# First slot's roots, layer 0's weight loads, and which engines compute the head's states

**Profiler page.** One profiled execution on the slowest core, in us unless ns is written; L12 is line 12 of the kernel. 1 busy time (PEld: TensorE's weight loads), 2 busy tenths in 40 slices (PEclk: granted clock), 3 DMA queues, 4 the chain that ended last, 5 costly groups with the idle time before them and its releaser, 6 DMA issues.

```text
span 1134.6 us, 31051 instructions; the slowest of 8 cores (1122.7 to 1134.6 us)
## 1 busy us (share of the span) xinstructions
PE 897.5 (79%) x12953; PEld 586.8 (52%) x12953; DVE 565.4 (50%) x1059; ACT 634.5 (56%) x1122; POOL 496.8 (44%) x738
## 2 busy tenths in 40 slices
PE   5238978887897889788988897889788496986847
PEld 2015656765676667667766773333111154555723
DVE  4355547754665665457645652222200376356257
ACT  2236657655655676566656766879887152641230
POOL 3884458753576743587534442222310251430020
PEclk9556589987998999899988996999889555555558
DMA  5276888787767797877677844434430200000000
GB/s 162 59 153 118 189 160 150 129 156 161 163 139 138 125 167 165 174 135 158 128 147 135 149 121 109 124 105 121 119 84 24 69 1 1 1 1 1 1 0 10
DMA packets 216128, 120.58 MB, mean 106 GB/s; under 512 B 183395, under 2 KB 184723, under 8 KB 215989
## 3 DMA queue, kind: packets, MB, share of 16 engines
q1 hardware_dynamic: 215989, 118.60, 50.7%
HBM read 61.52 MB, written 10.89 MB: 64 GB/s over the span
## 4 chain that ended last, share of the span: by engine, by line
PE 36%; ACT 17%; DMA 12%; DVE 12%; issue 9%; POOL 8%; SPq 6%; ACTq 0%; DVEq 0%; POOLq 0%
PE bank L203 13%; ACT dev L739 5%; DMA rows<-hidden 4%; DVE dev L891 4%; DMA scale<-rstd_dram 4%; ACT rows L798 4%; PE bank L1325 3%; PE bank L629 3%; POOL hidden L1106 3%; DMA rstd_dram<-rstd 2%; PE bank L616 2%; ACT squares L728 2%; SPq L345 2%; DVE half_inv L873 2%; PE bank L493 2%
## 5 line engine op out<-in xcount | busy, mean ns | idle before, releaser
L1106 POOL TENSOR_TENSOR hidden<-dev,hidden 128x512 f16<-128x512 f32 x160 | 188.9, 1181 | 339.9 <-ACT hidden L745 339.9
L739 ACT ACTIVATE dev<-dev,shift,gain 128x512 f32<-128x512 f32 x160 | 130.8, 817 | 189.8 <-DVE dev L891 188.7
L883 DVE TENSOR_SCALAR dev<-bank,bias 128x512 f32<-128x512 f32 x160 | 119.5, 747 | 188.3 <-PE bank L203 187.8
L891 DVE TENSOR_TENSOR dev<-dev,scale 128x512 f32<-128x512 f32 x160 | 134.0, 838 | 105.2 <-DMA scale<-rstd_dram 104.5
L728 ACT ACTIVATE squares<-dev 128x512 f32<-128x512 f32 x160 | 99.6, 622 | 56.3 <-DVE dev L883 55.9
L493 PE MATMUL bank<-squares,mean_sel 128*32 128x64 f32 x2560 | 76.7, 244 | 55.6 <-ACT squares L728 53.1
L203 PE MATMUL bank<-fwd_y,rows 128*128 128x52 f16 x1536 | 105.1, 229 | 18.7 <-DMA rows<-hidden 16.1
L203 PE MATMUL bank<-inv_y,half_inv 104*128 104x256 f16 x768 | 116.1, 292 | 0.0
L203 PEld LDWEIGHTS bank<-inv_y,half_inv 104*128 104x128 f16 x768 | 98.2, 148 | 33.9 <-issue 9.9
L203 PE MATMUL bank<-hidden,conv_w 128*128 128x512 f16 x384 | 115.6, 414 | 0.0
L203 PEld LDWEIGHTS bank<-fwd_y,rows 128*128 128x128 f16 x1536 | 99.8, 168 | 24.1 <-DMA rows<-hidden 16.1
(11 more groups left out here) (268 smaller groups left out, 1475.5 us busy)
## 6 DMA issues: line engine op xcount, KB each, us to landing
scale<-rstd_dram SPq DMA_DIRECT2D x160, 256.0 KB, 4.0
mix_w<-in_mix_w SPq DMA_DIRECT2D x16, 624.0 KB, 6.2
mix_w<-hidden SPq DMA_DIRECT2D x132, 64.0 KB, 2.0
rstd_dram<-rstd SPq DMA_DIRECT2D x160, 32.0 KB
spec_dram<-stage SPq DMA_DIRECT2D x32, 156.0 KB, 3.5
mixed<-spec_dram SPq DMA_DIRECT2D x16, 312.0 KB, 3.3
variants<-hidden SPq DMA_DIRECT2D x60, 64.0 KB, 2.0
rows<-hidden SPq DMA_TRANSPOSE x128, 4.5
```

The costliest lines, as they stand in the source:

```text
L739: act.activation(chunk, chunk, ACT.Gelu if 1 <= P < LAYERS else ACT.Identity, bias=shift[:, P:P + 1], scale=gain[:, P:P + 1]).then_inc(s[" ...
L883: dve.tensor_scalar(dev_chunk(g, t), conv_bank(g, t)[:], 1 / W_SCALE, bias[:, P:P + 1], ALU.mult, ALU.add).then_inc(s["dev_ready"], 1)
L891: dve.tensor_tensor(d, d, scale[n % SCALES][:], ALU.mult).then_inc(s["normed"], 1)
L1106: pool.tensor_tensor(state[:, QCOLS + t * CHUNK:QCOLS + (t + 1) * CHUNK], dev_chunk(g, t), state[:, t * CHUNK:(t + 1) * CHUNK], ALU.subtra ...
```

**Starting point.**

| what | value |
|---|---|
| median of 3 runs | 1132.67 us (1131.45 to 1137.55) |
| the profiled execution | 1136.76 us; span of its slowest core 1134.6 us |
| busy, share of the span | TensorE 79%, ScalarE 56%, VectorE 50%, GpSimd 44% |
| first piece of layer 0's spectral weights lands | 24.2 us |
| from 40 to 60 us | GpSimd busy 16.7 of 20 us, TensorE 8.1 at half clock (0.50); the same from 60 to 80 us, 16.8 and 8.1 |
| from 770 to 800 us | TensorE busy 26.2 of 30 us at clock 1.00, ScalarE 25.5, GpSimd 11.2, VectorE 8.7 |
| from 850 to 870 us | TensorE busy 19.7 of 20 us, ScalarE 19.0 |

**Reference program.**

```python
h = layer_norm(x @ fc0_w + fc0_b, ln0_g, ln0_b)              # [16, 64, 64, 32] on each core
for i in range(4):
    x1 = spectral_conv(h, w1[i], w2[i])                      # rfft2, 2 x 12 x 12 modes mixed, irfft2
    x2 = einsum("bchw,oc->bohw", h, conv_w[i]) + conv_b[i]
    h = layer_norm(x1 + x2, ln_g[i], ln_b[i])
    if i < 3: h = gelu(h)
h = gelu(h @ fc1_w + fc1_b); h = gelu(h @ fc2_w + fc2_b)     # the head
tokens = (h @ fc3_w + fc3_b)[..., 0]
# then one class token, and four small attention / expert blocks on 65 tokens an image
```

**Patch.** The roots of slot 0's second half are taken at the end of iteration -1 instead of behind the first state of iteration 0. `fc0_w` gets its own semaphore and is loaded first. Of layer 0's four weight pieces, piece 0 is loaded ahead of the second block of x and the late constants, and pieces 1 to 3 within iteration 0; they are centred in iterations -1 (one), 0 (two) and 1 (one) instead of two in each of -1 and 0. From iteration 17 on (`HEAD_FROM`), the last layer's states (gain and shift) and the squares are computed on VectorE and the rounding to float16 on GpSimd; in the iterations before, they stay on ScalarE.

```diff
@@ -217,6 +217,7 @@
              "h_high h_ready rows_in fy_done fy_high fy_taken "
              "fw_done fw_act fw_dve mix_done mix_act mix_low bias_ps "
              "fc1_done fc1_act fc2_done fc2_act fc3_done logit_taken tok_turned tok_ready")
+    names += " fc0_in"
     s = {n: sem(n) for n in names.split()}
     stacked_in = [sem(f"stacked_in{n}") for n in range(STACKS)]
     scale_in = [sem(f"scale_in{n}") for n in range(SCALES)]
@@ -230,7 +231,8 @@
     stage_out = stage[:].rearrange("p (f r c) -> p r f c", f=KY // 4, r=2)
 
 
-    loads = {"first_in": [(sign[:], "sign"), (raw["fc0_w"], "fc0_w"), (center[:], "center"), (bias_in[:], "bias_in")],
+    loads = {"fc0_in": [(raw["fc0_w"], "fc0_w")],
+             "first_in": [(sign[:], "sign"), (center[:], "center"), (bias_in[:], "bias_in")],
              "norm_in": [(mean_sel[:], "mean_sel"), (ident[:], "ident"),
                          (gain[:], "gain"), (shift[:], "shift")],
              "late_in": [(fwd_y[:], "fwd_y"), (fwd_w[:], "fwd_w"), (to_real[:], "to_real"),
@@ -302,9 +304,13 @@
     MODES_AT, TOKENS_AT = 3, 3
     WEIGHTS_AT = {1: 0, 2: 1}
     CENTER_AT = ((), (0, 1, 2), (3, 4, 5), (6,))
+
+    X_AT, FIRST_WEIGHTS_AT = 3, {(0, 1): 1, (0, 3): 2, (0, 5): 3}
+    FIRST_CENTER_AT = {1: (0, 1, 2), 2: (3, 4, 5), 4: (6,)}
     STACK_AT = {2: (0, 3), 4: (1, 0), 5: (1, 1), 7: (1, 2)}
 
     PAIRS = NCH * WQ // 2
+    HEAD_FROM = FORWARD + 1
 
 
     CONV_STEPS, LATE_STEPS = 5, 7
@@ -407,18 +413,17 @@
                                  hidden[i][q * CH:(q + 1) * CH, e * QCOLS + k * UNIT:e * QCOLS + (k + 1) * UNIT]
                                  ).then_inc(stacked_in[n % STACKS], 16)
 
+        for t, name in loads["fc0_in"]:
+            sp.dma_start(t, io[name]).then_inc(s["fc0_in"], 16)
         load_x(0)
         for group in ("first_in", "norm_in"):
             for t, name in loads[group]:
                 sp.dma_start(t, io[name]).then_inc(s[group], 16)
+        load_weights(0, 0)
         load_x(1)
         for t, name in loads["late_in"]:
             sp.dma_start(t, io[name]).then_inc(s["late_in"], 16)
-        for piece in range(WEIGHT_PIECES):
-            load_weights(0, piece)
         for g in range(-1, SLOTS):
-            if g + 3 < nq:
-                load_x(g + 3)
             if g == FORWARD + 1:
                 stack(0, EARLY_UNITS)
             for t in range(NCH):
@@ -428,6 +433,10 @@
                         store_rstd(of, half)
                 if 0 <= NCH * g + t + AHEAD < NCH * SLOTS:
                     load_scale(NCH * g + t + AHEAD)
+                if t == X_AT and g + 3 < nq:
+                    load_x(g + 3)
+                if (g, t) in FIRST_WEIGHTS_AT:
+                    load_weights(0, FIRST_WEIGHTS_AT[g, t])
                 if t == 0 and has_forward(g - 1):
                     turn(g - 1, T_FILLS - 1)
                 if t == MODES_AT and has_forward(g - 2):
@@ -502,7 +511,7 @@
                 pe.wait_ge(s["x_split"], g + 1)
             if 8 * g + t >= 2:
 
-                pe.wait_ge(s["dev_ready"], 8 * g + t - (1 if t == 0 or g <= FORWARD + 1 else 0))
+                pe.wait_ge(s["dev_ready"], 8 * g + t - (1 if g <= FORWARD + 1 or (g, t) == (FORWARD + 2, 0) else 0))
             if P == 0:
                 product(conv_bank(g, t)[:],
                         lambda e: fc0_w[:, (e * NCH + t) * 128:(e * NCH + t + 1) * 128],
@@ -817,13 +826,13 @@
             for t in range(NCH):
                 for f in first_takes(g, t):
                     half_high(g + 2, f)
-                if g >= 0:
+                if 0 <= g < HEAD_FROM:
                     gelu(g, t)
                 if t in TAKE_Y_AT and has_forward(g - 1):
                     spec_y_high(g - 1, TAKE_Y_AT[t][0])
-                if g >= 0:
+                if 0 <= g < HEAD_FROM:
                     high_h(g, t)
-                if following:
+                if following and g < HEAD_FROM:
                     square(g + 1, t)
                 if has_forward(g - 2) and not has_last_modes(g - 2) and t == 2:
                     take_mix(g - 2, 0)
@@ -890,6 +899,26 @@
             d = dev_chunk(g, t)
             dve.tensor_tensor(d, d, scale[n % SCALES][:], ALU.mult).then_inc(s["normed"], 1)
 
+        def last_state(g, t):
+
+            dve.wait_ge(s["normed"], 8 * g + t + 1)
+            if (g, t) == (HEAD_FROM, 0):
+
+                dve.wait_ge(s["gelu_done"], 8 * g)
+            chunk = dev_chunk(g, t)
+            dve.tensor_scalar(chunk, chunk, gain[:, LAYERS:LAYERS + 1], shift[:, LAYERS:LAYERS + 1],
+                              ALU.mult, ALU.add).then_inc(s["gelu_done"], 1)
+
+        def late_square(g, t):
+
+            dve.wait_ge(s["dev_ready"], 8 * g + t + 1)
+            if (g, t) == (HEAD_FROM + 1, 0):
+
+                dve.wait_ge(s["square_ready"], 8 * g)
+            dve.wait_ge(s["var_added"], 8 * g + t + 1 - SQ)
+            dve.tensor_tensor(squares[:, (t % SQ) * CHUNK:(t % SQ + 1) * CHUNK], dev_chunk(g, t), dev_chunk(g, t),
+                              ALU.mult).then_inc(s["square_ready"], 1)
+
         def spec_y_low(g, f):
             dve.wait_ge(s["fy_high"], A_FILLS * g + f + 1)
             dve.tensor_tensor(spec_y_view(1, f), turn_ps[f % 2][:, 0:8 * 2 * SK].rearrange(
@@ -989,7 +1018,7 @@
                 dve.scalar_tensor_tensor(out=fc1_w[low, :], in0=raw["fc1_w"][low, :], scalar=W_SCALE,
                                          in1=fc1_w[low, :], op0=ALU.mult, op1=ALU.subtract
                                          ).then_inc(s["late_step"], 1)
-        dve.wait_ge(s["first_in"], n_loads["first_in"])
+        dve.wait_ge(s["fc0_in"], n_loads["fc0_in"])
         for k in range(3):
             fold_step("fc0_w", "early_step", 0, k)
         dve.wait_ge(s["early_step"], 3)
@@ -1016,8 +1045,12 @@
                     normalize(g, t)
                 if following:
                     deviation(g + 1, t)
-                if t % HALF_NCH == 0:
+                if g >= HEAD_FROM:
+                    last_state(g, t)
+                if t % HALF_NCH == 0 and (g, t) != (0, 0):
                     root_ops(g, t, range(2))
+                if following and g >= HEAD_FROM:
+                    late_square(g + 1, t)
                 if t in TAKE_Y_AT and has_forward(g - 1):
                     spec_y_low(g - 1, TAKE_Y_AT[t][0])
                 if has_forward(g - 2) and not has_last_modes(g - 2) and t == 2:
@@ -1041,6 +1074,8 @@
                         take_logits(g - FORWARD - 2)
                     if t == 1 and g > FORWARD + 1:
                         take_tokens(g - FORWARD - 2)
+            if g == -1:
+                root_ops(0, 0, range(2))
             if has_forward(g - 1) and has_last_modes(g - 1):
                 for b in range(len(MIX_BANKS)):
                     mix_low(g - 1, b)
@@ -1101,8 +1136,11 @@
                                    ).then_inc(s["centered"], 1)
 
         def low_h(g, t):
+            state = hidden[g % nq]
+            if g >= HEAD_FROM:
+                pool.wait_ge(s["gelu_done"], 8 * g + t + 1)
+                pool.tensor_copy(state[:, t * CHUNK:(t + 1) * CHUNK], dev_chunk(g, t)).then_inc(s["h_high"], 1)
             pool.wait_ge(s["h_high"], 8 * g + t + 1)
-            state = hidden[g % nq]
             pool.tensor_tensor(state[:, QCOLS + t * CHUNK:QCOLS + (t + 1) * CHUNK],
                                dev_chunk(g, t),
                                state[:, t * CHUNK:(t + 1) * CHUNK], ALU.subtract
@@ -1128,15 +1166,23 @@
             for t in range(NCH):
                 if g >= 0:
                     low_h(g, t)
-                if t % HALF_NCH == 0:
+                if t % HALF_NCH == 0 and (g, t) != (0, 0):
                     of, half = (g, 1) if t == 0 else (g + 1, 0)
                     if 0 <= of < SLOTS:
                         root_rest(of, half)
-                if layer < LAYERS and quad < 2:
-
-                    piece, step = divmod(t, HALF_NCH)
+                piece, step = divmod(t, HALF_NCH)
+                if 0 < layer < LAYERS and quad < 2:
                     for part in CENTER_AT[step]:
                         center_weights(layer, 2 * quad + piece, part)
+                if g == -1 and t in FIRST_CENTER_AT:
+
+                    for part in FIRST_CENTER_AT[t]:
+                        center_weights(0, 0, part)
+                if 0 <= g <= 1 and 2 * g + piece + 1 < WEIGHT_PIECES:
+                    for part in CENTER_AT[step]:
+                        center_weights(0, 2 * g + piece + 1, part)
+            if g == -1:
+                root_rest(0, 1)
             if g + 3 < nq:
                 split_x(g + 3)
```

**Forecast.** The prediction took GpSimd's wait for the first weight piece to bound the start and a full ScalarE the head, with TensorE next: 1132.7 - 12 (start) - 15 (head) = 1106 us, between 1096 and 1118 us.

**Effect.** New time over old: 0.9866, so faster.

The changed kernel took 1120.4 us (median of 4 runs, 1118.4 to 1122.4) against 1132.4 us before; the ratio is 0.9866, 95% interval 0.9833 to 0.9898. That is 12.0 us by the medians and 15.2 us by the ratio. The forecast was 1106 us, with 1118 us as the upper end: the ratio puts the changed kernel at 1117.5 us, just inside it, and the median of its runs lies 2.4 us above it.

What follows compares the result with a forecast made beforehand.

Steps and rivals of the forecast that it cites:

- the one without convolutions: Head, third of the three slots' iterations: without ScalarE's states, rounding and squares it gains 6 to 7 us.
- The start: Start: first normalisation from 42.1 to near 34 us, fifth from 59.4 to near 46 us; counted as 12 us.
- the late piece: Start: weight piece 1, now asked for late, may hold GpSimd for 1 to 2 us.
- the fifth chunk's 13 us: Start: second root no longer behind the first state, stored during chunks 0 to 3; fifth normalisation 13 us earlier.
- The head: Head: states, rounding and squares leave full ScalarE; 4 us for each of two slots, 6 to 7 for the third: 15 us.
- TensorE is then the next limit: Head, iterations with convolutions: after ScalarE's relief TensorE, busy 42 us of 48, sets an estimated 44 us with its waits.
- The iteration before it: Head, one of the two slots forecast to go from 48 to 44 us: 4 us gained.
- The strongest way to end slower: Head: TensorE at half clock stretches two slots by some 15 us each, start gives nothing: about 1145 us; slower 0.02.

**Why the forecast had the direction and the start right, and the head too large.**

The measured gain has two causes of much the same size. With the head put back and only the start changed the kernel was 10.5 us faster (ratio 0.9907, 0.9884 to 0.9930); with the start put back and only the head changed, 7.3 us (0.9936, 0.9894 to 0.9978). The intervals overlap, and in the trace of the changed kernel the start had brought 8.2 us when slot 17's first root was stored, and the head 9.8 us from slot 17's second root on. At the start the main cause is that GpSimd no longer waits 8.8 us for the first weight piece before it can take the first root. In the head it is that two of the three iterations, the first and the one without convolutions, got 4.5 and 5.1 us shorter without ScalarE's states, rounding and squares.

**The start, forecast 12 us, was right in size.** The forecast said that GpSimd held the path by waiting for the first weight piece, that the first normalisation would come near 34 us and the fifth near 46 us, and that the late piece would hold GpSimd 1 to 2 us. On the slowest core they came at 33.2 and 45.7 us, and GpSimd waited 1.6 us for piece 1. The interval of the 10.5 us timed, 7.9 to 13.1 us, holds the 12 us. One mechanism was not in the forecast, which credited the moved second root with the fifth chunk's 13 us: alone that root brought nothing (ratio 0.9994). GpSimd had it ready 4.6 us earlier, but SyncE, in its own order, was waiting 8.0 us for GpSimd to split an x block, and sent the root off 3.8 us after it was ready. The loads and centring of the weights moved alone brought 6.5 us, and all together 10.5.

**The head, forecast 15 us, failed in one step:** ScalarE was said to be full and to set the 48 us of the iteration with convolutions beside the head, so that with its work gone "TensorE is then the next limit: busy 26.2 of 30 us, or 42 us of 48, and with its waits I estimate 44 us". That iteration took 48.4 us before and 48.8 us after (medians over the cores), although states, rounding and squares, 16.7 us of ScalarE's work, had left it. Two things were wrong.

The first is where it started from. TensorE was the fuller engine already: in the forecast's own window it was busy 26.2 of 30 us and ScalarE 25.5. And part of the 48 us was TensorE's clock: on the three cores of the kernel before that kept clock 1.00 the iteration took 46.8 us, with TensorE busy 42.7 us, waiting 2.9 us for ScalarE (core 0) and 1.5 us at the slot boundary for its logits.

The second is the waits, and the change itself made the new one. VectorE works in program order, and at a slot boundary it took the logits behind the next slot's first normalisation, roots and, now, state and square. TensorE, which turns the logits, waited 1.5 us there on every core before and 2.9 to 4.8 us after, and behind the longer wait it ran 6.8 us at half clock on every core: over the iteration it was busy 45.1 us at clock 0.93. With only the taking of the logits moved to the front of VectorE's list, TensorE needed 44.8 us from turning one slot's logits to turning the next one's, on all eight cores, at clock 1.00 and busy 42.3 us (45.6 us from one taking of logits to the next, as the takings moved too). So of the 4.8 us between 44 and 48.8, 4.0 us are the new wait and its clock, and 0.8 us are TensorE's own work and other waits, which the estimate put too low. Against the 46.8 us of before at the same clock the moved work and the moved logits together bring 2.0 us: on core 0 TensorE's waits for ScalarE fell from 2.9 to 1.6 us and the one at the boundary from 1.5 to 0.6 us. The kernel before with its logits taken first was not run, so how much of the 2.0 us needs the moved work at all stays open.

Nor did that gain all reach the end: the head's end came 1.9 us earlier than in the changed kernel. At the last boundary TensorE then waited 2.3 to 4.5 us in place of 0.9, because the last slot's last scale came no earlier through DRAM, and there the logits still stood behind the normalisation that needs it.

Two other kernels, each the changed one with one thing halved, fit this. Halving the columns of ScalarE's second GELU took 1.0 us off this iteration, but 3.1 us off the head that runs alone: ScalarE does not bind it. Halving TensorE's second product freed 6.3 us of its busy time (45.1 to 38.8) and gave 1.6 us, because TensorE then stood 5.7 to 8.9 us at the boundary: VectorE's first normalisation there waits for a scale on its way through DRAM, behind 8.2 us of other loads that SyncE issues first, and the logits stood behind it.

The other terms held better. The iteration before it, forecast at 4 us, gave 4.5 us, and the one without convolutions, forecast at 6 to 7 us, gave 5.1 us, down to 37.3 us against the head's own 35.5.

**The sum.** The parts give 10.5 + 7.3 = 17.8 us; the whole change gave 15.2 us by the ratio (0.9866) and 12.0 by the medians, and the intervals cover the difference. The forecast's 27 us were too many by 9 us or more; that the time by the ratio still fell within the range, by half a microsecond, was luck, and by the medians it did not. The metric takes the slowest of eight cores, and in the one profiled execution of each kernel this moved less than the median one: the median core went from 1129.2 to 1112.1 us, by 17.1, but the slowest from 1134.6 to 1120.6 us, by 14.0. The same instructions from slot 4's to slot 17's first root took 499.4 to 504.5 us on the cores before and 500.0 to 506.2 us after. A few us of spread between cores in unchanged code are in every comparison; what makes a core fast or slow there stays open, and with it the last 3 to 5 us between the parts and the medians.

**The strongest way to end slower** was TensorE at half clock through the head. It came in small: 6.8 us behind the boundary's wait, not the whole iteration. Its price of 15 us a slot does not follow from its own numbers: work that is busy 42 us at full clock would be busy some 84 us at half clock, 36 us more than the 48.

**What to carry to other kernels.**

Work that is moved to an engine with room still stands in that engine's program order: look for the result that another engine waits for behind it, and put that first. When an estimate of the next limit is made from busy time, go from one boundary of the repeating period to the next, take the period on a core at full clock, look whether the engine you relieve is the fuller one at all, and ask which waits the change itself makes longer. A result that is ready earlier pays only if the queue that sends it on is not blocked in its own order by a wait for something else.

**What the runs showed of the hardware.**

VectorE's multiply by the scale (two inputs in on-chip memory, 128x512, float32) got slower when GpSimd was given the rounding beside it. The instructions by line and shape, VectorE, 700 to 790 us, slowest core (busy us, mean ns), before:

```profile
...
L891 DVE TENSOR_TENSOR dev<-dev,scale 128x512 f32<-128x512 f32 x14 | 9.6, 687 | 1.0 <-DMA scale<-rstd_dram 1.0
...
```

After:

```profile
...
L900 DVE TENSOR_TENSOR dev<-dev,scale 128x512 f32<-128x512 f32 x14 | 15.6, 1111 | 0.0
...
L919 DVE TENSOR_TENSOR squares<-dev 128x512 f32<-128x512 f32 x13 | 8.9, 684 | 0.0
L909 DVE TENSOR_SCALAR dev<-dev,gain,shift 128x512 f32<-128x512 f32 x13 | 7.7, 594 | 0.0
...
```

The same instruction took 1111 ns in place of 687, and GpSimd's remainder 1458 ns in place of 1216. The Trainium skill, page "SBUF — State Buffer", section "Who interferes with whom", says that a VectorE instruction with two SBUF inputs contends with a GpSimd instruction that reads SBUF; the multiply's 1111 ns agree. The square, which also reads two inputs from SBUF, took 684 ns. What parts them in the traces of all eight cores, 700 to 790 us, is which engine started first. The 14 multiplies with no GpSimd instruction beside them took 681 to 693 ns, and the 7 beside which GpSimd started later 678 to 693 ns. The 95 that started while GpSimd's rounding or remainder was running took 1144 ns in the mean (691 to 1643). All 96 squares had started before GpSimd's instruction, and took 676 to 689 ns. VectorE had room (23.8 of 48 us busy), so this cost time at most where TensorE waits for VectorE, at the slot boundary.

TensorE's granted clock fell behind a short wait within a busy stretch, but the length of the wait does not settle it alone. In the iteration with convolutions of the kernel before, the wait of 1.5 us was followed by no fall on three cores (clock 1.00 over the iteration), by 3.4 us at half clock on four (0.96 or 0.97) and by 6.8 us on one (0.93). In the changed kernel waits of 2.9 to 4.8 us were followed by 6.8 us at half clock on every core (0.93). With the head's part alone, waits of 3.2 and 3.4 us were followed by 3.4 us at half clock on two cores. Without the wait the clock was 1.00 on all eight. And with the start's part alone, two cores had a clock of 0.79 and 0.81 over that iteration with the wait at 1.5 us. At half clock nine matmuls of the convolution took 2.8 us from the first start to the last end, in place of 1.5 us.
